# The second expert weights asked for ahead of the experts' numbers, in a fused attention and expert layer

### What does this kernel compute?

```
xn = layernorm(x)                                   # x: (4, 1024, 256)
# attention, per token: 5 mixtures of x and the token before
x5 = xn + (x_last - xn) * (tanh(xx @ A) @ Bp + lam) # -> w_in, k_in, v_in, r_in, g_in
w = td_miu + tanh(w_in @ tdA) @ tdB
k = k_in @ Wk.T * exp(min(w, 0));  v = v_in @ Wv.T;  r = r_in @ Wr.T
g = tanh(g_in @ Wg1) @ Wg2
y[t] = r[t] . (S + u * k[t] v[t]);  S = S * exp(w[t]) + k[t] v[t]
attn = (groupnorm(y) * g) @ Wo.T
# experts: E = 8, hidden 512
expert = argmax(softmax(xn @ Wr + br));  p = its probability
h = relu(xn @ W1[expert] + b1[expert])
ffn = (h @ W2[expert] + b2[expert]) * p
out = x + attn + ffn
```

### What was edited?

VectorE copies the table and derives the row numbers first, and finds the experts' numbers after. SyncE asks for W2 as soon as the table is done, and waits for the experts' numbers and asks for the first bias row after that.

```diff
@@ vector_program
             levels(1, 0, 6)
-            experts_of_tiles()
             table()
             rows_of_tiles()
+            experts_of_tiles()
             grow(1, 0, 64, 6)
@@ sync_program
             for e in range(E):
                 sp.dma_start(w1[...], io["W1"][e]...).then_inc(s["ew1"], 16)
-            sp.wait_ge(s["ex"], 1)
-            bias(0)
             sp.wait_ge(s["inv"], 1)
             for e in range(E):
                 sp.dma_start(w2[...], io["W2"][e]...).then_inc(s["ew2"], 16)
+            sp.wait_ge(s["ex"], 1)
+            bias(0)
             for h in range(1, NU - 2):
                 half(h)
```

### What did one profiled run look like?

One profiled execution on the slowest core, in us unless ns is written; L12 is line 12 of the kernel. 1 busy time (PEld: TensorE's weight loads), 2 busy tenths in 40 slices (PEclk: granted clock), 3 DMA queues, 4 the chain that ended last, 5 costly groups with the idle time before them and its releaser, 6 DMA issues.

```text
span 607.1 us, 18589 instructions
## 1 busy us (share of the span) xinstructions
PE 555.6 (92%) x7278; PEld 483.7 (80%) x7278; DVE 451.4 (74%) x1124; ACT 298.8 (49%) x625; POOL 187.9 (31%) x148
## 2 busy tenths in 40 slices
PE   2778889988999999999999999999999999999884
PEld 2557677877898989898887889898789888788783
DVE  6979899988587786858676868768685867686722
ACT  4874273434535546463735364554446373535351
POOL 4401010121333342432433224325133343322523
PEclk9999798999999999999999999999999999999998
DMA  8979424599342243132432223432304243121423
GB/s 283 272 252 303 124 82 132 125 360 297 81 67 75 45 85 58 36 90 44 92 51 71 45 71 57 85 45 61 72 21 90 42 94 48 28 45 29 63 44 35
DMA packets 49799, 60.73 MB, mean 100 GB/s; under 512 B 5057, under 2 KB 44098, under 8 KB 49570
## 3 DMA queue, kind: packets, MB, share of 16 engines
q1 hardware_dynamic: 36898, 44.72, 25.8%
q0 software_dynamic: 11840, 14.42, 15.8%
q10 hardware_dynamic: 976, 0.41, 0.2%
HBM read 40.79 MB, written 23.07 MB: 105 GB/s over the span
## 4 chain that ended last, share of the span: by engine, by line
PE 70%; DVE 17%; issue 4%; DMA 3%; ACT 2%; SPq 2%; POOL 1%; ACTq 0%; DVEq 0%; POOLq 0%
PE F L642 12%; PE LL L521 8%; PE F L634 8%; PE G L457 8%; PE YB L610 4%; PE G L489 4%; PE YB L567 4%; PE G L426 4%; PE G L473 4%; PE YB L565 3%; DVE mix L1014 2%; DMA w<-in_W 2%; SPq L1825 2%; DVE small L813 2%; DVE mix L1022 2%
## 5 line engine op out<-in xcount | busy, mean ns | idle before, releaser
L1672 POOL DMA_INDIRECT out<-rows,dst_row x39 | 65.6, 1683 | 198.0 <-DVE rows L1136 187.2
L642 PE MATMUL F<-w,hsT 128*128 x312 | 76.3, 387 | 3.1 <-ACT hsT L1493 1.6
L634 PE MATMUL F<-xsT,w1s 128*128 128x128 f32 x624 | 76.7, 276 | 1.3 <-ACT xsT L1475 1.3
L634 PEld LDWEIGHTS F<-xsT,w1s 128*128 128x128 f32 x624 | 73.9, 192 | 2.6 <-ACT xsT L1475 1.6
L1014 DVE SCALAR_TENSOR_TENSOR mix<-G,vec,ba 128x256 f32<-128x256 f32 x160 | 69.5, 476 | 6.4 <-PE G L426 6.4
L1493 ACT ACTIVATE hsT<-F,b1c 128x128 f32<-128x128 f32 x156 | 44.6, 368 | 54.0 <-PE F L634 53.9
L1066 DVE TENSOR_TENSOR RK<-RK,D 128x256 f32<-128x256 f32 x112 | 51.5, 460 | 25.5 <-issue 24.2
L1050 DVE COPY_PREDICATED AP_<-msk,LL 128x256 f32<-128x256 uint32 x96 | 51.3, 534 | 25.3 <-PE LL L521 22.5
L642 PEld LDWEIGHTS F<-w,hsT 128*128 128x128 f32 x312 | 57.1, 190 | 11.9 <-issue 3.6
L521 PEld LDWEIGHTS LL<-RK 64*64 64x64 f32 x2560 | 45.9, 136 | 21.6 <-issue 17.1
L521 PE MATMUL LL<-RK 64*64 64x32 f32 x2560 | 54.5, 223 | 6.9 <-DVE D L1068 6.9
(11 more groups left out here) (171 smaller groups left out, 1098.0 us busy)
## 6 DMA issues: line engine op xcount, KB each, us to landing
cd<-cd_d SPq DMA_DIRECT2D x30, 320.0 KB, 5.5
w<-in_W SPq DMA_DIRECT2D x16, 512.0 KB
cd_d<-w SPq DMA_DIRECT2D x32, 160.0 KB, 2.7
b2t<-in_b SPq DMA_DIRECT2D x39, 128.0 KB
w<-in_x SPq DMA_DIRECT2D x8, 512.0 KB, 9.4
xn_d<-w SPq DMA_DIRECT2D x8, 512.0 KB
out<-in_x SPq DMA_DIRECT2D x8, 512.0 KB, 5.1
out<-res POOLq DMA_DIRECT2D x16, 256.0 KB, 4.6
```

What stands on the lines that cost most here:

```text
L634: i1 = pe.matmul(FB[:, k * P:(k + 1) * P], w1s[:, cc, k, :], xsT[:, cc, :], start=(cc == 0), stop=(cc == 1))
L642: i1 = pe.matmul(FB[:, 0:C], hsT[:, k, :], w2[:, bass.ds(number[f] * (HC * C) + k * C, C)], start=(k == 0), stop=(k == HC - 1))
L1672: pool.indirect_dma_start(io["out"], bass.IndirectOffsetOnAxis(dst_row[:, f:f + 1], 0), ys[:, f % 2, :], None, compute_op=ALU.add).then_in ...
```

### What were the times without the change?

| | |
|---|---|
| median of 3 runs | 612.1 us (608.62 to 613.11) |
| profiled execution | 608.76 us |
| its span | 607.1 us |
| PE / PEld busy | 555.6 us (92%) / 483.7 us (80%) |
| DVE / ACT / POOL busy | 451.4 us (74%) / 298.8 us (49%) / 187.9 us (31%) |
| chain that ended last | PE 70%, DVE 17%, issue 4%, DMA 3%, ACT 2%, SPq 2% |
| mean granted clock of TensorE | 0.989 |

### What happened to the run time?

Change in run time: +0.68%.

The changed kernel takes 615.09 us (median of 11 runs, 613.09 to 617.23) beside 611.84 us (11 runs, 608.52 to 614.67) for the kernel before: a ratio of 1.0068, 95% interval 1.0047 to 1.0089. The two medians lie 3.3 us apart; the ratio, which is taken over all runs, stands for about 4.2 us. Its profiled execution took 613.42 us, with a span of 611.8 us against 607.1.

What follows compares the result with a forecast made beforehand. Bound at 120 to 155 us by full DMA engines and compute engines in program order: 152.3 + 0.51 + 0.60 + 1.89 + 0.67 = about 156.0, down product 3.5 us later; forecast 615.6 us, range 610.5 to 620.5.

Steps and rivals of the forecast that it cites:

- Early asking doesn't fill the DMA engines sooner: At 120 to 155 us: transfers already back to back, so asking for W2 some 5 us earlier only makes a queue longer.
- The row lands at the end of W2: SyncE's queue: the first bias row, now behind all of W2, should land at about 152.3 us.
- The path: scaling, copy of V, receptance, level, down product: First half steps: ScalarE stands still about 10 us at the scaling, delaying each following step; down product 3.5 us later.
- The mis-sized term: receptance and level at full clock: TensorE before the first down product: receptance put in at 1.89 us and level at 0.67 us.
- Nothing is made up later: Down product to the end: TensorE is busy over 90%, so little of the 3.5 us is made up.
- VectorE's new order is worth nothing: VectorE: source rows about 1 us earlier, experts' numbers as much later; nobody waits for either then, so 0.
- The 1.52 us wait for W2 as the most that an earlier landing could return: TensorE's first down product, at 152.46 us: its 1.52 us wait for W2 bounds the gain in this stretch.
- other side: SyncE's queue: bias row lands before about 147, ScalarE is in time, the 1.52 us wait goes; about 610.8 us.

### Why the kernel became slower, and where the prediction was right and wrong

The cause is the first row of b2, which SyncE now asks for behind W2. ScalarE stands 9.46 us at the scaling of that row, ahead of the copy of V in its program, TensorE waits 4.29 us for that copy, and the first down product comes 4.36 us later. That W2 is asked for sooner does no harm: with W2 early and the row still ahead of it, the kernel took 0.9976 times as long as before (0.9948 to 1.0005). With that row alone moved behind W2, and all else as before, the kernel took 1.0063 times as long (1.0033 to 1.0093); the whole change gave 1.0068 (1.0047 to 1.0089). With the whole change in place but ScalarE scaling that row after its urgent copies, it took 0.9947 (0.9918 to 0.9976), so the loss passes through ScalarE's program order.

- **Early asking doesn't fill the DMA engines sooner.** The prediction said that W2's requests only lengthen a queue. Right: the DMA share was 1.05 before W2 was asked for, and lay between 1.04 and 1.18 from there to 150 in the changed kernel. SyncE began its eight requests 4.8 us sooner and was held in them until 142 in both kernels, 16.79 us instead of 12.57.
- **The row lands at the end of W2.** Right, and the size nearly so: it was put at about 152.3 and released the scaling at 151.59; in the kernel with the later scaling, where both landings can be read, it came 0.2 us after W2's. The prediction named the place in the queue; it left out that the request itself comes 13.3 us later (143.02 instead of 129.72), since SyncE is held in W2's requests ahead of it. Whether the row then waited behind W2 in its queue or only for full DMA engines, the runs don't part.
- **The path: scaling, copy of V, receptance, level, down product.** Right, each step is a row of the trace: ScalarE waited 9.46 us, TensorE 4.29 us, and the down product came 4.36 us later (156.82 against 152.46) where 3.5 was forecast.
- **The mis-sized term: receptance and level at full clock.** They were put in with 1.89 and 0.67 us, the durations of the kernel before, and took 3.23 and 1.01, since the granted clock fell to 0.50 after TensorE's standstill. That is 1.68 us that the sum left out; the row's landing 0.7 us sooner hid a part. That the predicted 615.6 us lies only 0.5 us from the measured 615.09, with the delay put too low by 0.9 us in the rows, is luck in part. With TensorE repeating a product through the wait, the clock stayed at 1.00, the two took 1.97 and 0.67, and the loss came out at 1.0039 (1.0005 to 1.0072). The two intervals overlap, but the mean granted clock of all executions agrees: 0.982 in the changed kernel, 0.981 with the row alone moved, 0.986 with TensorE kept busy, 0.984 before.
- **Nothing is made up later.** Right: 454.6 us from the down product to the end in the trace before, 455.0 in the one after.
- **VectorE's new order is worth nothing.** Right: alone it gave 0.9995 (0.9973 to 1.0017).
- **The 1.52 us wait for W2 as the most that an earlier landing could return.** Too low. It is the wait of one execution. Another one with SyncE's order of before (VectorE's order alone changed) waited 2.45 us, and then the down product itself took 3.66 us instead of 1.99 at the lower clock: 4.1 us together. With W2 asked for early and the row asked for by ScalarE on its own queue, the kernel took 0.9964 (0.9940 to 0.9989), some 2 us less than before, and the kernel with the later scaling took 0.9947. Their intervals overlap, but both lie below 1. The prediction had such a gain only in its other side, as the 1.52 us wait going away. It didn't go: 1.56 and 1.42 us remained in their traces. What brings the gain stays open; the early request is likely, since VectorE's order alone brought nothing, but both kernels changed the row's handling too, and these runs don't part the two. In these two kernels the down product started 31.7 us after W1's request, at full clock, against 32.2 and 32.7 us with W2 asked for late, the second with the clock down; but the third kernel with early asking, the row ahead of W2, took 33.7 us, and its clock fell too. That early asking makes the long wait with the fall of the clock behind it rarer fits the times, but is only argued: one trace of each kernel can't show it.

The other side that the prediction allowed, the row landing before 147 in spite of its place, didn't happen in any of the four traces in which it was asked for behind W2: ScalarE started its scaling at 150.7 to 154.0.

### What carries over to other kernels?

When a large transfer is moved ahead in an issuing engine's program, look at what small transfer it overtakes: with several megabytes outstanding the issuing engine itself stands still, and the small one is asked for only when it comes free: 13.3 us later here, with 8.5 us more to its landing. Then look at who waits for the small one in program order, and what urgent work stands behind that wait. Where it can't be asked for earlier, use its data later in the consumer's order: that alone gave 0.9947 here where the change without it gave 1.0068. In the sum of a new standstill of TensorE of a few microseconds, put in the work behind it at the lower clock too: 1.68 us here, behind a standstill of 4.29 us.

### What did the runs show of the hardware?

- The same eight requests of 512 KB took SyncE 4.0 to 5.0 us as W1, with little outstanding, and 12.3 to 17.1 us as W2 behind W1 (up to 3.4 us for one), and where TensorE waited for W2, SyncE came free 9.7 to 11.1 us before the last of them released the down product.
- TensorE's clock fell from 1.00 to 0.50 after waits for W2 of 2.45 and 2.56 us in two executions, and after 3.97 and 4.29 us for the copy of V in two others; it stayed at 1.00 after waits for W2 of 1.42, 1.52 and 1.56 us in three. About a microsecond more of waiting for W2 cost 1.1 to 1.7 us more in the product behind it. (The Trainium skill, in TensorE: Matmul & The Clock Gate, section Part 1: The HAM clock gate, gives the two levels as 1.2 and 2.4 GHz; that the work right behind the waits with a fall took 1.5 to 1.8 times as long as at full clock, never twice, agrees.)
